# Gated cross attention with FFN: order of work, buffers and banks in the closing attention slots

## The diff under test

Constants `PT_TWO` = 54 and `TURN_EARLY` = 59 are new. P^T has a second buffer (in `wq_hi[:, 0]`, `wq_lo[:, 0]`) for odd units from 55 on, where it had one from 56 on, and ScalarE and GpSimd split P^T two units ahead from slot 53 on, where they did from slot 56 on. Output products of odd units of the last group write bank 1, whose last use before is a rope projection; the others write bank 6. The blocks gate 0 and up 0 are loaded at slot 57, where they were at slot 60, and their four sums stand one each in slots 59 to 62 of VectorE, where they stood two each in 61 and 62. From slot 58 on the transpose of probabilities is done one unit further ahead, at the end of the slot. The rows of the last LN stand directly behind the copy of O^T in slots 59 to 63, one slot later for rows 0 to 3; row 5 follows the loop; the Silu table load moves from slot 62 to the end of slot 63.

```diff
+    PT_TWO = UNITS - 10
+    TURN_EARLY = UNITS - 5
+    sum_weights = [("gate", 0, 0), ("up", 0, 0)]
-        ps_o, ps_wo = bank[5], bank[6]
+        ps_o = bank[5]
         def pt(u):
-            return (wq_hi[:, 0, :], wq_lo[:, 0, :]) if u >= UNITS - B and u % 2 else (pt_hi[:, :], pt_lo[:, :])
+            return (wq_hi[:, 0, :], wq_lo[:, 0, :]) if u > PT_TWO and u % 2 else (pt_hi[:, :], pt_lo[:, :])
+        def ps_wo(u):
+            return bank[1] if u >= UNITS - B and u % 2 else bank[6]
...
                 if u + 2 < UNITS:
                     for blk in slot_weights(u + 2):
+                        if blk not in sum_weights:
+                            load_w(blk)
+                if u == UNITS - B + 1:
+                    for blk in sum_weights:
                         load_w(blk)
...
             def project_out(u):
                 pe.wait_ge(ot_lo_ok, u + 1)
-                if u >= 1:
-                    pe.wait_ge(acc_ok, u)
+                if u == UNITS - B + 1:
+                    pe.wait_ge(cos_ok, len(rope_no))
+                elif u >= 1:
+                    pe.wait_ge(acc_ok, u - 1 if u > UNITS - B else u)
...
             def p1(f):
-                if f == AHEAD_GATE - 1:
+                if f == 1:
                     pe.wait_ge(acc_ok, UNITS)
...
             def take_probs(u):
-                    act.wait_ge(o_done, u - 1 if u > UNITS - B else u)
+                    act.wait_ge(o_done, u - 1 if u > PT_TWO else u)
...
+            take_probs(0)
             exponentials(3)
             normalise(2)
-            take_probs(0)
...
             for u in range(UNITS):      # ScalarE
                 take_outputs(u)
-                if g < G - 1 or b == 0:
+                if g == G - 1 and b >= 3:
+                    last_row(b - 3)
+                    if b >= 4:
+                        take_x_half(b - 4)
+                if u < PT_TWO:
                     take_probs(u + 1)
...
+                if PT_TWO <= u + 1 and u + 2 < UNITS:
+                    take_probs(u + 2)
                 if g == G - 1:
-                    if b >= 4:
-                        take_x_half(b - 4)
-                    if 2 <= b <= 5:
-                        last_row(b - 2)
-                    if u + 2 < UNITS:
-                        take_probs(u + 2)
-                    if b == 6:
-                        act.activation(nmax[:, 0, 0:1], minus_half[:, 0:1], ACT.Silu)
-                    if b == 7:
-                        last_row(4)
-                        last_row(5)
                     for blk in first_weights(u):
                         split_w(blk)
+                    if b == 7:
+                        act.activation(nmax[:, 0, 0:1], minus_half[:, 0:1], ACT.Silu)
...
+            last_row(5)
             take_x_late(0)
...
             for u in range(UNITS):      # VectorE
                 split_outputs(u)
-                if g == G - 1 and b in (5, 6):
-                    weight_sums(0, (b - 4,))
-                if u + AHEAD - 2 < UNITS:
+                if g == G - 1 and 3 <= b <= 6:
+                    weight_sums(0, ((1, 3, 2, 4)[b - 3],))
+                if u < TURN_EARLY and u + AHEAD - 2 < UNITS:
                     turn_probs(u + AHEAD - 2)
...
                 if u + AHEAD < UNITS:
                     row_max(u + AHEAD)
+                if TURN_EARLY <= u + 1 < UNITS - AHEAD + 2:
+                    turn_probs(u + AHEAD - 1)
...
             for u in range(UNITS):      # GpSimd
-                if g < G - 1 or b == 0:
+                if u < PT_TWO:
                     split_probs(u + 1)
...
-                if g == G - 1 and u + 2 < UNITS:
+                if PT_TWO <= u + 1 and u + 2 < UNITS:
                     split_probs(u + 2)
```

More of the change, by code:

```diff
@@ L567, in project_out @@
                     c = slice(h * P, (h + 1) * P)
-                    product(ps_wo[:, :], (ot_hi[:, u % 2, c], ot_lo[:, u % 2, c]), (weight(w, True), weight(w, False)),
+                    product(ps_wo(u)[:, :], (ot_hi[:, u % 2, c], ot_lo[:, u % 2, c]), (weight(w, True), weight(w, False)),
                             h == 0, h == HPG - 1).then_inc(wo_done, 1)
@@ L1137, in weight_sums @@
                     dve.tensor_tensor(s1, u[:, 0:HB], u[:, HB:DM], ALU.add).then_inc(s_ok, 1)
+                if 3 in which:
                     dve.tensor_tensor(s3, g[:, 0:HB], u[:, 0:HB], ALU.subtract).then_inc(s_ok, 1)
@@ L1141, in weight_sums @@
                     dve.tensor_tensor(s2, s1, g[:, 0:HB], ALU.subtract).then_inc(s_ok, 1)
+                if 4 in which:
                     dve.wait_ge(s_ok, 4 * f + 3)
@@ L1193, in add_out @@
                 b = u % B
-                dve.scalar_tensor_tensor(out=acc[:, b, :], in0=ps_wo[:, :], scalar=gate_tanh[:, 0:1],
+                dve.scalar_tensor_tensor(out=acc[:, b, :], in0=ps_wo(u)[:, :], scalar=gate_tanh[:, 0:1],
                                          in1=acc[:, b, :], op0=ALU.mult, op1=ALU.add).then_inc(acc_ok, 1)
@@ L1372, in _ @@
                 early_gate(f)
-            weight_sums(1, (1, 2))
+            weight_sums(1, (1, 3, 2, 4))
             for f in range(FC):
@@ L1379, in _ @@
                 if 1 <= f < FC - 1:
-                    weight_sums(f + 1, (1, 2))
+                    weight_sums(f + 1, (1, 3, 2, 4))
                 if f >= 1:
```

## The computation

```python
# x, ctx: (8, 128, 512); 32 query heads in 8 groups of 4, head size 128; D_FF = 1376
x = x + tanh(g_xattn) * attention(layernorm(x), ctx, ctx, mask, wq, wk, wv, wo)
    # q, k with rope; softmax(q k^T / sqrt(128), masked) v, then @ wo
x = x + tanh(g_ffn) * ffn(layernorm(x))
    # (silu(xf @ W_gate^T) * (xf @ W_up^T)) @ W_down^T
return x
```

## Where the time went without the edit

| | before |
|---|---|
| time, median of 3 (lowest to highest) | 736.61 us (735.49 to 737.22) |
| profiled execution, its own time | 737.46 us |
| its span | 735.6 us |
| granted TensorE clock | 1.00 |
| busy TensorE / VectorE / ScalarE / GpSimd | 98% / 64% / 66% / 52% |
| TensorE busy in 520 to 540, 540 to 550, 550 to 560, 560 to 570, 570 to 580 us | 18.93, 9.63, 9.02, 8.95, 9.55 us |
| TensorE busy in 580 to 640 us | 60.00 us |
| TensorE busy in 640 to 735 us | 92.05 of 95 us |

### One profiled run, no edit

How to read it: one execution, slowest core, us unless ns; L and a number is a source line. 1 busy time by engine, 2 the same in 40 slices (tenths; PEclk the granted TensorE clock), 3 DMA queues, 4 the chain that set the end, 5 groups by cost and what they waited for, 6 DMA issues and landing times. The chain is left out here.

```text
span 735.6 us, 11440 instructions
## 1 busy us (share of the span) xinstructions
PE 721.2 (98%) x3622; PEld 610.5 (83%) x3622; DVE 470.9 (64%) x832; ACT 485.9 (66%) x1327; POOL 385.7 (52%) x330
## 2 busy tenths in 40 slices
PE   7999999999999999999999999999998999999998
PEld 7977888888888888888888888888776788888876
DVE  5777666656576665556566565567687976768731
ACT  5889887767687775767787576767877654433331
POOL 3747565444465552546565354534587645445343
PEclk9999999999999999999999999999999999999999
DMA  8413433323333313333332323123553133222231
GB/s 311 150 30 115 145 126 99 92 91 97 100 119 116 112 59 99 106 97 116 124 105 89 111 88 115 49 68 95 164 170 117 33 96 101 72 87 58 72 129 58
DMA packets 69995, 76.85 MB, mean 104 GB/s; under 512 B 7856, under 2 KB 41264, under 8 KB 69936
## 3 DMA queue, kind: packets, MB, share of 16 engines
q1 hardware_dynamic: 69936, 76.12, 32.8%
HBM read 57.21 MB, written 18.87 MB: 103 GB/s over the span
## 5 line engine op out<-in xcount | busy, mean ns | idle before, releaser
L1436 POOL TENSOR_TENSOR q_rot<-rope_c,rope_s 128x512 f32<-128x512 f32 x64 | 82.8, 1294 | 172.1 <-DVE rope_s L1155 172.1
L1150 DVE TENSOR_TENSOR rope_c<-bank,tables 128x512 f32<-128x512 f32 x80 | 55.3, 691 | 150.3 <-ACT swap L853 150.3
L852 ACT ACTIVATE swap<-bank 64x512 f32<-64x512 f32 x80 | 47.7, 596 | 111.1 <-PE bank L470 110.8
L468 PE MATMUL bank<-xn_hi,wq_hi 128*128 128x512 f32 x256 | 102.4, 400 | 0.0
L468 PE MATMUL bank<-wo_hi,ot_hi 128*128 128x512 f32 x256 | 100.0, 391 | 1.2 <-issue 1.2
L469 PE MATMUL bank<-xn_lo,wq_hi 128*128 128x512 f32 x256 | 100.0, 391 | 0.0
L470 PE MATMUL bank<-xn_hi,wq_lo 128*128 128x512 f32 x256 | 99.8, 390 | 0.0
L469 PE MATMUL bank<-wo_lo,ot_hi 128*128 128x512 f32 x256 | 99.7, 390 | 0.0
L470 PE MATMUL bank<-wo_hi,ot_lo 128*128 128x512 f32 x256 | 99.7, 389 | 0.0
L866 ACT ACTIVATE prob<-bank,nmax 128x128 f32<-128x128 f32 x256 | 89.9, 368 | 2.3 <-DVE nmax L1174 2.2
L874 ACT ACTIVATE prob<-prob,rinv 128x128 f32<-128x128 f32 x240 | 77.0, 394 | 12.8 <-DVE rinv L1178 12.8
(11 more groups left out here) (199 smaller groups left out, 1800.5 us busy)
## 6 DMA issues: line engine op xcount, KB each, us to landing
p_scratch<-turned SPq DMA_DIRECT2D x64, 256.0 KB, 2.0
pt_raw<-p_scratch SPq DMA_DIRECT2D x256, 64.0 KB, 2.0
raw<-in_w_ffn SPq DMA_DIRECT2D x55, 256.0 KB, 2.7
raw<-in_wq SPq DMA_DIRECT2D x32, 256.0 KB, 2.9
raw<-in_wo SPq DMA_DIRECT2D x32, 256.0 KB, 3.0
q_rot<-in_ctx_t SPq DMA_DIRECT2D x8, 256.0 KB, 5.8
raw<-in_wv SPq DMA_DIRECT2D x8, 256.0 KB, 2.7
raw<-in_wk SPq DMA_DIRECT2D x8, 256.0 KB, 2.8
```

The source lines that it names most:

```text
L468: pe.matmul(out_ps, lh, rh, start=first, stop=False)
L852: act.activation(swap[0:P // 2, n % 2, :], ps[P // 2:P, :], ACT.Copy)
L1150: dve.tensor_tensor(heads(rope_c[:, n % 2, :]), heads(ps_rope[n % 2][:, :]), over_heads(cos_k if unit[2] == 0 else cos_q), ALU.mult).then_ ...
L1436: pool.tensor_tensor(rotated(unit), rope_c[:, n % 2, :], rope_s[:, n % 2, :], ALU.add).then_inc(rot_ok, 1)
```

## Forecast, written ahead of the run

TensorE was taken to bound the kernel where the change acts. Waits of 3.6 us plus 1.2 hidden made 4.8; less 0.5, 736.6 - 4.3 = 732.3 us, range 730.9 to 734.9.

## On the chip

New time over old: 0.997, so close to no change.

The changed kernel takes 734.40 us (median of 8 runs, 733.36 to 735.49) against 736.73 us before (8 runs); the ratio is 0.997, 95% interval 0.9961 to 0.9978. That is 2.2 to 2.3 us less, where 4.3 were forecast. The time lies inside the forecast's range, but only about half of the forecast gain arrived.

A forecast was written before the change was run, and what follows sets the result against it.

The forecast's parts named there:

- seven waits of TensorE: TensorE's idle before the FFN: three for issue (1.2 us), two for P^T's low part (1.1), one row (1.1), one O^T (0.2).
- what the modelled ends hide: Idle is counted from a modelled matmul end, so each of seven waits costs about 0.17 us more, 1.2 in all.
- TensorE bounds these slots, and what is saved arrives at the end: From 500 us to the first FFN sums TensorE idles only in short waits; the FFN behind hardly leaves it idle.
- The three waits put down to issue: TensorE's waits for VectorE's add_out, 1.2 us; with alternating banks each product needs an add one slot earlier, long done.
- both waits for P^T's low part: TensorE's two waits for GpSimd's low part of the probabilities, 1.1 us; a second P^T buffer from slot 55 removes them.
- the 1.1 us ahead of the transposes: TensorE's wait for a last-LN row ahead of the transposes of x; the row right behind O^T removes it.
- the 0.2 for O^T: TensorE's wait for O^T's low part, 0.2 us; it goes since ScalarE no longer holds O^T behind a row.
- The chain from the last add to the t sums: Between the last add and the first products with t sums: the chain keeps its length.
- 0.5 us off for VectorE and for that chain: Deduction of 0.5 us: VectorE gets two transposes in one closing slot, and the chain to the t sums stays.
- The strongest way to end slower: VectorE's last transposes or late blocks hold O^T back 1 us or more in six slots: 737.8 us; slower 0.04.

## Review

### Why the prediction was right in direction and wrong in size

Main cause of the measured outcome: the rows of the last LN now stand one slot later on ScalarE. Before, ScalarE waited for GpSimd's shift ahead of these rows (1.92 and 0.97 us in its slots 60 and 61), with O^T behind the row, and the shifts came 5.0 and 4.5 us apart where TensorE had 3.8 us of work a slot. In the changed kernel the shift is there when the row's turn comes. With only ScalarE's old order put back into the changed kernel the time was 736.1 us, ratio 0.9998 (0.9984 to 1.0012): no measurable gain is left. The move needs the weight blocks asked for early beside it: alone it gave a ratio of 1.0002, with the blocks 0.9985. What takes 0.9985 to 0.997 was not run by itself. It comes with the early P^T, the transposes one unit ahead and the second bank; the trace shows 1.22 us less of waiting for P^T's low part at slot 55, and the second bank alone gave 1.0002.

The step of the forecast that failed is its sum. It took seven waits of TensorE (3.6 us of idle, 4.8 us with what the modelled ends hide), counted each as worth its full length, took off 0.5 us and came to 4.3 us; 2.2 to 2.3 arrived. The waits had one pacer in part, and new ones of 2.8 us came up behind them. Step by step:

- *TensorE bounds these slots, and what is saved arrives at the end*: right. From the scores of slot 54 to the first product with t sums the changed kernel took 2.2 us less, and from there to the end the same time (156.8 and 156.9 us).
- *The three waits put down to issue are waits for the add and go with the second bank*: they went, but their 1.2 us (1.7 by starts) were no gain of the bank. With the second bank alone the kernel took 736.5 us (1.0002), and the waits stood ahead of O^T and the row instead (0.7 us more each). With one bank in the changed kernel that stretch was 56.8 and 57.1 us, against 57.6 and 56.9 with two, and the times were 733.1 and 733.0 us, against 734.4 and 735.0. Why one bank has the lower times is open: most of the difference in the profiles lies in the first 15 us, where no bank differs. Waits on a path that something else paces were added up as if each were worth its length.
- *The second buffer takes away both waits for P^T's low part*: half right. The loss of 1.22 us at slot 55 went; that of 0.43 us at slot 58 became 0.54, behind a stretch in which GpSimd worked without idle from 525.6 us on and brought the low part at 532.8.
- *The row behind O^T takes away the 1.1 us ahead of the transposes and the 0.2 for O^T*: mis-sized. By starts these were 1.22 and 0.41 us and both went, but 0.14 + 0.63 + 0.46 us came ahead of the transposes of batches 1 to 3 (in a second profile of the same kernel 0.23 us only, and 0.20 more for O^T). ScalarE now waited for P^T's fetch, whose queue needed 4.06 us and more a unit. With the last four fetches in one transfer no wait for a row was left, but TensorE came to the first FFN product no sooner than in that second profile (41.8 and 41.7 us).
- *The chain from the last add to the t sums keeps its length*: wrong by 0.8 us. GpSimd reached the last LN late, behind a weight block and its work from the slots before. With that block moved behind the last LN TensorE's wait fell from 1.22 to 0.45 us. The time was 733.5 us, whose interval still overlaps with the changed kernel's.
- *0.5 us off for VectorE and for that chain*: too little, and VectorE was not where it went. VectorE was put at about 4 us of work in a closing slot of 4.35 us; the trace of the kernel before has 3.2, 2.9 and 3.5 us in slots 60 to 62, of 4.3 to 4.5 us each. What came back was 2.8 us by starts: 1.2 for rows, 0.8 for the t sums, 0.5 for slot 58 and 0.2 for O^T of slot 60, to be set against the 5.0 us lost before.
- *The strongest way to end slower, blocks that compete or come late for the sums*: not in the changed kernel, but the late form was real. With rows moved and blocks left late, VectorE stood 1.24 us for them, TensorE 2.39 us, and its clock was granted at 0.53 for the next 3.5 us.
- Not seen at all: taking P^T of unit 0 one step earlier on ScalarE took 0.5 us off the waits for its low part near the start, in all seven profiles that have it against all four that do not.

The time of 734.4 us lies 2.1 us above the forecast of 732.3. That the range of 730.9 to 734.9 us held it is owed to the range's width, and not to the sum.

### What to carry to other kernels

Before waits in a row of slots are added up, look for what paces them: take one instruction of each slot on the side engines, and compare its distance from slot to slot with the bottleneck's own work (here 4.5 to 5.0 us against 3.8). A buffer for one wait behind such a pacer only moves the idle to the next wait. When the pacer is gone, the next one (here a queue with 4.06 us a unit) and whatever arrives just in time (here two weight blocks) set the gain. Small late chains have to be gone through as well: 1.3 us of work that could wait, ahead of a small LN operation, went with a loss of 0.8 us. And a profile is one execution: two of the same kernel differed by 0.7 us in the stretch under study, as much as some of the effects looked for.

### What the runs showed of the hardware

One idle of 2.39 us cost more than itself. With the rows moved and the weight blocks left late, the granted clock behind it was 0.53 for 3.5 us and matmuls of 512 columns followed at 0.43 us in place of 0.23, some 1.6 us over eight matmuls. Behind idles of 1.8 us in two other kernels (the one before with the second bank alone, and the changed one with ScalarE's old order) it stayed at 1.00.

The first 15 us differ from profile to profile, though all eleven hold the same work there but for one reordered copy. TensorE waited 0.7 to 2.2 us for V's first weights. Behind that wait 14 to 27 matmuls of 256 columns followed 0.21 us apart, where 0.12 is usual, in nine of the profiles, at a cost of 1.3 to 2.5 us, and 2 in the other two (the changed kernel with ScalarE's old order, and one of the two runs of it with one bank). The profile shows the granted clock as 1.00 there in all but one (the kernel with the second bank alone: 0.50 to 0.51 from 10 to 13 us), so that the column of the clock alone does not show such a stretch; the distance between starts does. Both together make most of the spread at slot 54, which came anywhere from 516.8 to 519.7 us. That is more than most effects under study here, so that the stretch between two fixed matmuls was the better measure.
